# Expert tiles with the first layer's weights stationary and fetched for each tile

**Profiler page.** How to read it: one execution, slowest core, us unless ns; L and a number is a source line. 1 busy time by engine, 2 the same in 40 slices (tenths; PEclk the granted TensorE clock), 3 DMA queues, 4 the chain that set the end, 5 groups by cost and what they waited for, 6 DMA issues and landing times. The chain is left out here.

```text
span 1862.7 us, 27328 instructions
## 1 busy us (share of the span) xinstructions
PE 1630.1 (88%) x9257; PEld 1067.7 (57%) x9258; DVE 959.9 (52%) x1778; ACT 759.0 (41%) x1430; POOL 475.5 (26%) x517
## 2 busy tenths in 40 slices
PE   1799999999999999999999972229999999478998
PEld 0466666666666666666666652216666666345566
DVE  4355556555555555555565656202222222577875
ACT  1355455545554454545544531012222222234554
POOL 1132332333333323332333321330000000653220
PEclk9999999999999999999999995569999999699999
DMA  4100000000000000000000019133333332300000
GB/s 161 31 1 13 1 12 12 12 1 12 12 1 12 12 13 1 12 13 7 7 13 4 1 36 325 38 101 102 115 102 115 104 113 88 118 21 20 23 12 23
DMA packets 66432, 84.81 MB, mean 46 GB/s; under 512 B 7532, under 2 KB 56600, under 8 KB 66328
## 3 DMA queue, kind: packets, MB, share of 16 engines
q1 hardware_dynamic: 63256, 75.02, 12.4%
q0 software_dynamic: 3072, 8.39, 1.4%
HBM read 66.62 MB, written 16.78 MB: 45 GB/s over the span
## 5 line engine op out<-in xcount | busy, mean ns | idle before, releaser
L590 DVE TENSOR_SCALAR_CACHE_REDUCE at_probs<-ps,at_ctx_nmx 128x1024 f32<-128x1024 f32 x256 | 318.6, 1282 | 301.6 <-PE ps L380 301.6
L357 POOL TENSOR_SCALAR at_probs<-at_probs,at_rden 128x1088 f32<-128x1088 f32 x256 | 296.7, 1172 | 164.2 <-DVE at_rden L598 164.2
L532 ACT ACTIVATE at_pt<-ps 128x512 f32<-128x512 f32 x256 | 138.9, 595 | 487.1 <-PE ps L394 487.1
L525 ACT ACTIVATE at_probs<-at_probs,at_nmx 128x1088 f32<-128x1088 f32 x256 | 306.4, 1202 | 7.2 <-DVE at_probs L590 6.8
L394 PEld LDWEIGHTS ps<-ident,at_probs 128*128 128x128 f32 x2048 | 227.2, 141 | 119.1 <-issue 66.1
L394 PE MATMUL ps<-ident,at_probs 128*128 128x128 f32 x2048 | 272.8, 276 | 2.4 <-ACT at_pt L532 2.4
L380 PE MATMUL ps<-at_k_nat,at_q_nat 64*128 64x512 f32 x1024 | 254.4, 615 | 5.8 <-issue 2.6
L415 PE MATMUL ps<-at_pt,at_v_tok 128*64 128x256 f32 x2048 | 249.1, 385 | 0.0
L415 PEld LDWEIGHTS ps<-at_pt,at_v_tok 128*64 128x64 f32 x2048 | 135.8, 136 | 95.0 <-issue 37.7
L604 DVE COPY at_pt<-ps 128x512 f32<-128x512 f32 x256 | 164.4, 684 | 48.4 <-PE ps L394 48.4
L352 POOL COPY at_probs<-at_s_ctx 128x128 f32<-128x128 f32 x128 | 37.0, 289 | 541.1 <-PE ps L400 396.0
(11 more groups left out here) (225 smaller groups left out, 1938.8 us busy)
## 6 DMA issues: line engine op xcount, KB each, us to landing
ex_b1r<-in_L_ffn_b SPq DMA_DIRECT2D x40, 512.0 KB, 3.8
ex_w<-in_L_ffn_w SPq DMA_DIRECT2D x16, 1024.0 KB, 12.8
slot_rows<-zero SPq DMA_DIRECT2D x1, 5120.0 KB, 16.5
ex_rows<-slot_rows SPq DMA_DIRECT2D x40, 128.0 KB, 2.1
ex_b2r<-in_L_ffn_b SPq DMA_DIRECT2D x40, 128.0 KB, 2.9
slot_results<-ex_y SPq DMA_DIRECT2D x40, 128.0 KB, 2.7
at_w_pair<-in_L_xattn_Wkv SPq DMA_DIRECT2D x32, 128.0 KB, 2.4
x_sb<-in_x SPq DMA_DIRECT2D x1, 2048.0 KB, 9.0
```

The lines of the kernel that those rows point to most:

```text
L357: nc.gpsimd.tensor_scalar(cols, cols, rden[:, g % SLOTS, h:h + 1], 1.0, ALU.mult, ALU.mult).then_inc(normed, 1)
L525: nc.scalar.activation(cols, cols, ACT.Exp, bias=nmx[:, s, h:h + 1], scale=-1.0, accum_out=den[:, s, h:h + 1]).then_inc(exp_done, 1)
L532: nc.scalar.activation(pt[:, (m // 2) % 2, 0, 4 * i:4 * i + 4, (m % 2) * P:(m % 2) * P + P], ps[:, TB + i, :].rearrange("p (c q) -> p c q" ...
L590: nc.vector.tensor_scalar(probs[:, s, token_cols(h)], psf[:, 1024 * h:1024 * h + TOK], -1.0, ctx_nmx[:, t // 4, c:c + 1], ALU.mult, ALU.mi ...
```

**Timings so far.**

| what | before |
|---|---|
| median of three runs (lowest to highest) | 1864.43 us (1863.17 to 1864.98) |
| the profiled execution, time and span | 1864.47 us, 1862.7 us |
| TensorE busy over the span | 1630.1 us (88%) |
| DMA traffic over the span | 84.81 MB |
| expert stage, 1280 to 1560 us: TensorE busy in each 40 us | 39.05 to 39.25 us |
| granted TensorE clock there | 1.00 |
| DMA share there | 0.32 to 0.36, 101 to 114 GB/s |

**Computes.**

```python
residual = x
xn = (x - mu) * jax.lax.rsqrt(var + LN_EPS) * gamma + beta
probs = jax.nn.softmax(jnp.einsum('bld,de->ble', xn, gate_w), axis=-1)
w, idx = jax.lax.top_k(probs, TOP_K)                      # TOP_K = 2, E = 8
w = w / jnp.sum(w, axis=-1, keepdims=True)
cw = jnp.sum(w[..., None] * jax.nn.one_hot(idx, E, dtype=x.dtype), axis=2)
h = jax.nn.gelu(jnp.einsum('bld,edh->eblh', xn, w1) + b1[:, None, None, :], approximate=False)   # w1: 8 x 256 x 1024
out_e = jnp.einsum('eblh,ehd->ebld', h, w2) + b2[:, None, None, :]                               # w2: 8 x 1024 x 256
output = jnp.einsum('ble,ebld->bld', cw, out_e)
return output + residual
```

**Modification.** The first layer's operands are exchanged: 128x128 blocks of w1 are stationary and the turned rows move, 128 columns at a time, so the hidden tile comes out with the hidden index on the partitions. Its transposes and their copies are gone. b1 is loaded once, turned, and given to Gelu as its bias by partition; Gelu reads PSUM and writes the second layer's stationary operand, in eight instructions per tile. w1 is no longer kept in SBUF: SyncE fetches the tile's expert's 1 MB into one of two buffers, in the place where it loaded b1. The second layer has two PSUM banks. There are 39 tiles instead of 40, the most that the padding can need. In TensorE's step the first layer of s+1 comes first, then the rows of s+2, then the second layer of s.

```diff
--- before.py
+++ after.py
@@ -20,7 +20,7 @@
 KCH = TPB + 1
 FF = 1024
 E = 8
-SLOT_TILES = 2 * (TILES + E // 2)
+SLOT_TILES = 2 * TILES + E - 1
 ROUND = 12582912.0
 LEAD = 8
@@ -802,29 +802,32 @@
 def expert_tiles(nc, a, ident, ps, gamma, beta, slots, results, tile_expert, weights):
-    w1, w2, w_loaded = weights
+    w2, w_loaded = weights
     with ExitStack() as ctx:
         sb = lambda n, s, dt=F32: ctx.enter_context(nc.sbuf_tensor(f"ex_{n}", s, dt))
         sem = lambda n: ctx.enter_context(nc.semaphore(f"ex_{n}"))
         FC = FF // P
         rows = sb("rows", [P, 2, D])
-        b1r = sb("b1r", [P, 2, FF])
+        b1r = sb("b1r", [E * FC, P])
+        b1t = sb("b1t", [P, E * FC])
         b2r = sb("b2r", [P, 2, D])
         xt = sb("xt", [P, 2, DC, P])
-        hid = sb("hid", [P, 2, FF])
         hid_t = sb("hid_t", [P, 2, FC, P])
         y = sb("y", [P, 2, D])
-        rows_loaded, b1_loaded, b2_loaded, stored = ([sem(f"{n}{j}") for j in range(2)]
-                                                     for n in ("rows_loaded", "b1_loaded", "b2_loaded", "stored"))
-        x_turned, x_evac, h_done, h_biased, h_act = (sem(n) for n in ("x_turned", "x_evac", "h_done", "h_biased", "h_act"))
-        g_turned, g_evac_act, g_evac_dve, y_done, y_biased = (sem(n) for n in ("g_turned", "g_evac_act", "g_evac_dve", "y_done", "y_biased"))
-        XB, HB, TB, YB = 0, 1, 5, 7
+        w1s = sb("w1s", [P, 2, DC * FF])
+        rows_loaded, w1_loaded, b2_loaded, stored = ([sem(f"{n}{j}") for j in range(2)]
+                                                     for n in ("rows_loaded", "w1_loaded", "b2_loaded", "stored"))
+        b1_loaded, b1_turned, b1_ready = sem("b1_loaded"), sem("b1_turned"), sem("b1_ready")
+        x_turned, x_evac, h_done, h_act, y_done, y_biased = (sem(n) for n in (
+            "x_turned", "x_evac", "h_done", "h_act", "y_done", "y_biased"))
+        XB, HB, YB = 0, 2, 6
         NT = SLOT_TILES
+        LAST = NT - 1
         block = ctx.enter_context(nc.Block())
         @block.sync
         def _(sp):
-            for s in rows_loaded + b1_loaded + b2_loaded + stored:
+            for s in rows_loaded + w1_loaded + b2_loaded + stored:
                 sp.sem_inc(s, LEAD)
             def load(s, j, store):
@@ -832,28 +835,31 @@
                 sp.wait_ge(x_turned, s - 1 + LEAD)
                 sp.dma_start(rows[:, j, :], slots[ds(s * P, P), :]).then_inc(rows_loaded[j], 16)
-                sp.wait_ge(h_biased, s - 1 + LEAD)
-                sp.dma_start(b1r[:, j, :], a["L0_ffn_b1"][ds(e, 1), :].partition_broadcast(P)).then_inc(b1_loaded[j], 16)
+                sp.wait_ge(h_done, s * 2 - 2 + LEAD)
+                sp.dma_start(w1s[:, j, :].rearrange("p (c h) -> p c h", c=DC),
+                             a["L0_ffn_w1"][ds(e, 1), :, :].rearrange("e (c p) h -> p (e c) h", p=P)).then_inc(w1_loaded[j], 16)
                 sp.wait_ge(y_biased, s - 1 + LEAD)
                 sp.dma_start(b2r[:, j, :], a["L0_ffn_b2"][ds(e, 1), :].partition_broadcast(P)).then_inc(b2_loaded[j], 16)
                 if store:
                     sp.dma_start(results[ds((s - 2) * P, P), :], y[:, j, :]).then_inc(stored[j], 16)
+            sp.dma_start(b1r[:], a["L0_ffn_b1"].rearrange("e (f p) -> (e f) p", p=P)).then_inc(b1_loaded, 16)
             for j in range(2):
                 load(j, j, False)
-            with sp.Fori(1, NT // 2) as u:
+            with sp.Fori(1, LAST // 2) as u:
                 for j in range(2):
                     load(u * 2 + j, j, True)
+            load(LAST, 0, True)
+            for s in (LAST - 1, LAST):
+                sp.wait_ge(y_biased, s + 1 + LEAD)
+                sp.dma_start(results[s * P:(s + 1) * P, :], y[:, s % 2, :]).then_inc(stored[s % 2], 16)
             for j in range(2):
-                sp.wait_ge(y_biased, NT - 1 + j + LEAD)
-                sp.dma_start(results[(NT - 2 + j) * P:(NT - 1 + j) * P, :], y[:, j, :]).then_inc(stored[j], 16)
-            for j in range(2):
-                sp.wait_ge(stored[j], NT // 2 * 16 + LEAD)
+                sp.wait_ge(stored[j], (NT + 1 - j) // 2 * 16 + LEAD)
         @block.tensor
         def _(pe):
-            for s in (x_turned, h_done, g_turned, y_done):
+            for s in (x_turned, h_done, y_done):
                 pe.sem_inc(s, LEAD)
             def turn_rows(s, u, j):
@@ -863,127 +869,98 @@
                     mm = nc.tensor.transpose(ps[:, XB, c * P:(c + 1) * P], rows[:, j, c * P:(c + 1) * P], ident[:])
                 mm.then_inc(x_turned, 1)
-            def first_layer(s, j):
-                e = pe.value_load(tile_expert[0:1, ds(s, 1)], min_val=0, max_val=E - 1)
+            def first_layer(s, u, j):
+                pe.wait_ge(w1_loaded[j], (u + 1) * 16 + LEAD)
                 pe.wait_ge(x_evac, s * DC + DC + LEAD)
-                pe.wait_ge(h_biased, s - 1 + LEAD)
-                for nb in range(2):
+                pe.wait_ge(h_act, (s - 1) * FC + LEAD)
+                for f in range(FC):
                     for c in range(DC):
-                        mm = nc.tensor.matmul(ps[:, HB + 2 * j + nb, :], xt[:, j, c, :],
-                                              w1[:, ds(e * (DC * FF) + (c * FF + nb * 512), 512)],
+                        mm = nc.tensor.matmul(ps[:, HB + 2 * j + f // 4, (f % 4) * P:(f % 4) * P + P],
+                                              w1s[:, j, c * FF + f * P:c * FF + f * P + P], xt[:, j, c, :],
                                               start=(c == 0), stop=(c == DC - 1))
-                mm.then_inc(h_done, 1)
-            def turn_hidden(s, j):
-                pe.wait_ge(h_act, s + 1 + LEAD)
-                pe.wait_ge(g_evac_act, s + LEAD)
-                pe.wait_ge(g_evac_dve, s + LEAD)
-                for f in range(FC):
-                    mm = nc.tensor.transpose(ps[:, TB + f // 4, (f % 4) * P:(f % 4) * P + P],
-                                             hid[:, j, f * P:(f + 1) * P], ident[:])
                     if f % 4 == 3:
-                        mm.then_inc(g_turned, 1)
+                        mm.then_inc(h_done, 1)
             def second_layer(s, j):
                 e = pe.value_load(tile_expert[0:1, ds(s, 1)], min_val=0, max_val=E - 1)
-                pe.wait_ge(g_evac_act, s + 1 + LEAD)
-                pe.wait_ge(g_evac_dve, s + 1 + LEAD)
-                pe.wait_ge(y_biased, s + LEAD)
+                pe.wait_ge(h_act, s * FC + FC + LEAD)
+                pe.wait_ge(y_biased, s - 1 + LEAD)
                 for f in range(FC):
-                    mm = nc.tensor.matmul(ps[:, YB, 0:D], hid_t[:, j, f, :], w2[:, ds(e * (FC * D) + f * D, D)],
+                    mm = nc.tensor.matmul(ps[:, YB + j, 0:D], hid_t[:, j, f, :], w2[:, ds(e * (FC * D) + f * D, D)],
                                           start=(f == 0), stop=(f == FC - 1))
                 mm.then_inc(y_done, 1)
             def step(s, j, nxt):
                 if nxt:
-                    turn_rows(*nxt)
-                turn_hidden(s, j)
-                if nxt:
-                    first_layer(nxt[0], nxt[2])
+                    first_layer(*nxt[:3])
+                    turn_rows(nxt[0] + 1, *nxt[3:])
                 second_layer(s, j)
+            pe.wait_ge(b1_loaded, 16)
+            nc.tensor.transpose(ps[:, XB + 1, 0:E * FC], b1r[:, :], ident[0:E * FC, 0:E * FC]).then_inc(b1_turned, 1)
             turn_rows(0, 0, 0)
-            pe.wait_ge(w_loaded, 32 * E)
-            first_layer(0, 0)
-            with pe.Fori(0, NT // 2 - 1) as u:
-                step(u * 2, 0, (u * 2 + 1, u, 1))
-                step(u * 2 + 1, 1, (u * 2 + 2, u + 1, 0))
-            step(NT - 2, 0, (NT - 1, NT // 2 - 1, 1))
-            step(NT - 1, 1, None)
+            first_layer(0, 0, 0)
+            turn_rows(1, 0, 1)
+            pe.wait_ge(w_loaded, 16 * E)
+            with pe.Fori(0, LAST // 2 - 1) as u:
+                step(u * 2, 0, (u * 2 + 1, u, 1, u + 1, 0))
+                step(u * 2 + 1, 1, (u * 2 + 2, u + 1, 0, u + 1, 1))
+            step(LAST - 2, 0, (LAST - 1, LAST // 2 - 1, 1, LAST // 2, 0))
+            first_layer(LAST, LAST // 2, 0)
+            second_layer(LAST - 1, 1)
+            second_layer(LAST, 0)
         @block.scalar
         def _(act):
-            for s in (x_evac, h_act, g_evac_act):
+            for s in (x_evac, h_act):
                 act.sem_inc(s, LEAD)
             def rows_out(s, j):
                 act.wait_ge(x_turned, s + 1 + LEAD)
-                act.wait_ge(h_done, s - 1 + LEAD)
+                act.wait_ge(h_done, s * 2 - 2 + LEAD)
                 for c in range(DC):
                     nc.scalar.activation(xt[:, j, c, :], ps[:, XB, c * P:(c + 1) * P], ACT.Identity,
                                          bias=beta[:, c:c + 1], scale=gamma[:, c:c + 1]).then_inc(x_evac, 1)
             def gelu(s, j):
-                act.wait_ge(h_biased, s + 1 + LEAD)
```

(73 more changed lines are left out.)

**Estimate beforehand.** The prediction took the expert stage as bound by TensorE, with the weights' fetch not quite hidden: 40 x 8.4 = 336 us becomes 39 x 8.2 = 320 us, and with the start about 20 to 22 us are saved: 1843 us, 8 in 10 between 1816 and 1862.

**Effect.** New time over old: 1.0284, so slower.

The changed kernel takes 1917.97 us, the median of four runs (1914.54 to 1920.90), against 1864.70 us for the kernel before (four runs, 1863.17 to 1866.82). The ratio is 1.0284, with a 95% interval from 1.0259 to 1.0310: slower by about 53 us. The profiled execution has a span of 1919.2 us, 56.5 us more than before.

A forecast was written before the change was run, and what follows sets the result against it.

The forecast's parts named there:

- TensorE at about 7.5 us a tile: Expert stage: without eight transposes (1.04 us) and the 0.19 us wait, TensorE needs about 7.5 us a tile, not 8.4 us.
- 8.2 us with the fetch of the weights: Expert stage: the weights' fetch does not quite hide, so a tile takes about 8.2 us, not 7.5.
- 0.19 us wait for the turned rows: TensorE's step in the expert stage: this wait goes from each tile, beside eight transposes of 1.04 us.
- The first layer was put at 3.6 to 4.2 us: Expert stage: 32 records of 128 columns with 32 stationary loads replace eight records of 3.70 us.
- The 1 MB was to land in 5.5 us: Weights' fetch: landing time reckoned between 512 KB in 3.8 us and 2 MB in 9.0 us.
- the fetch would not quite hide: SyncE's order: weights issue 3.4 us after the b2 addition starts, land 5.5 us later; one 7.5 us step lies between.
- 7.5 and 8.9 us: Expert stage: two steps take 8.9 us, b2 addition to weights landed, plus one 7.5 us step; about 8.2 us a tile.
- 1815 us forecast for a hidden fetch: Whole kernel: about 1815 us, were the weights' fetch hidden, instead of 1843 us.
- the stage's ends: Expert stage's start: about 2 us longer wait for weights; the first tile's exposed bias, Gelu and transposes, about 6 us, go.
- strongest way to slower: First layer: 190 ns stationary loads do not overlap 128-column matmuls; 6.1 us, tile 9.6 us, kernel about 1900 us; slower 0.12.

**Why the prediction was wrong.**

The forecast was 1843 us with TensorE at about 7.5 us a tile, and 8.2 us with the fetch of the weights; the kernel took 1918 us, at 10.4 us a tile. The main cause is that the rows of a tile now come too late for the place at which TensorE turns them. With the rows' load alone issued a tile earlier the same kernel takes 1843.5 us: 74.4 us of the time, more than the whole loss of 53 us, hang on that one load.

**The step that failed.** The forecast took the 0.19 us wait for the turned rows out of each tile and put nothing in its place. It followed SyncE's order for the weights and not for the rows, which stand in the same order directly in front of them. SyncE issues both behind the b2 load, which waits for the b2 addition at the end of a step. Before, rows so issued were turned at the start of the next step. From the start of the addition that released SyncE to the issue were 2.9 us, they landed 2.1 us later, and the step that hid this lasted 8.4 us. The change turns the rows of a tile further on, so the issue falls into the very step that needs them, and only the first layer of 3.73 us lies in between. The issue comes 2.42 us after the start of the addition, the landing takes 2.2 us, and TensorE stands for 1.50 us on average (1.4 to 1.8 us).

**What the wait drags along.** Three costs make up most of what lies between the forecast's 7.5 us a tile and the measured 10.4 us. The wait itself is 1.50 us. Behind it TensorE reads the expert's number for the second layer, which no queued matmul covers any more: 0.66 us; with that read ahead of the wait the gap is 0.0 and the kernel takes 1882.4 us. And after these pauses the clock falls to 1.2 GHz in one tile in four, where the second layer takes 5.2 to 5.4 us; on average it takes 4.12 us instead of 3.62 us. The pauses stand in every tile and are about as long where the clock stays at 2.4 GHz, so what singles out the fourth tile stays open; with the rows issued a tile earlier these pauses and the half clock are both gone from the same stretch of the profiled execution, though TensorE then waits 1.2 to 2.2 us for the weights in every second step. The forecast had none of the three.

**What was right.** The first layer was put at 3.6 to 4.2 us with 128-column matmuls, and measures 3.73 us. The 1 MB was to land in 5.5 us, and takes 5.0 us, or 5.4 us once the rows are issued early. That the fetch would not quite hide is also right, though it can't be seen in the changed kernel. There, a fetch of 32 KB in place of the megabyte changes nothing (1916.3 us), because the late rows leave the weights time enough. With the rows issued a tile earlier the fetch binds as forecast, in every second step: steps of 7.34 us alternate with steps of 8.6 to 9.6 us, 8.1 us a tile on average, where 7.5 and 8.9 us were forecast, 8.2 us a tile. With the fetch cut to 32 KB as well the kernel takes 1809.1 us, near the 1815 us forecast for a hidden fetch; that nearness is partly luck. A tile takes 7.24 us there instead of 7.5 us, 10 us less over the stage. But the forecast also took 6 us off and put 2 us on for the stage's ends, and nothing came of these: 40 tiles of 8.43 us less 39 of 7.24 us are 55 us, all that this run saves.

**The rivals.** The forecast's strongest way to slower was that stationary loads would not overlap with short matmuls. It was put at 6.1 us for the first layer and about 1900 us for the kernel; 6.1 us are the 32 loads alone, and with 3.6 us of matmuls that do not overlap them it would have been 9.7 us. That the kernel came out near 1900 us is chance. The trace shows that they do overlap: each load lasts 192 ns, yet 32 pairs take 3.73 us, 0.117 us each, against 0.113 us for half of a 256-column record of the second layer, which has half as many loads for its columns. The Trainium skill, on the page "TensorE: Matmul & The Clock Gate", section "Part 3: Packing small matmuls — row/col tiling", says that weight loads overlap with matmuls in flight only when their row groups differ; these loads all use the 128 rows, and they do overlap, so here the measurement decides. (The same section also names a background weight buffer as a reason to pull a load ahead, which fits.) That the fetch's traffic or ScalarE's eight Gelus and table loads are the loss is refuted by two runs: the small fetch changes nothing by itself, and with the rows issued early and the small fetch TensorE is busy 40.00 of 40 us beside the same table loads.

**The two orders together.** Moving the turning behind the second layer, with the loads as late as the change has them, also removes the wait and gives 1862.7 us; the first layer then waits 1.07 us per tile for the copies of the turned rows. So it is neither order alone, but the late load meeting the early use.

**What to carry to other kernels.**

When a change moves a use earlier in a step, follow the load of every operand, not only of the new one, back through the order in which its queue issues it: a load that waits behind another operand's semaphore has the deadline of its own use and the release of the other's. The Trainium skill says on the page "DMA: Bandwidth & Descriptors", section "Rules for kernel authors", to issue a DMA early and wait for it late; here one load issued a tile earlier was worth 74 us. And price a small wait on the bounding engine with what it uncovers: here 1.50 us of waiting cost another 1.2 us a tile, 0.66 us in a bared register read and 0.50 us in a slower second layer, mostly by a halved clock.

**What the runs showed of the hardware.**

- A pause of 1.07 us per step of 8.6 to 8.9 us, in the run that turns the rows last, left the granted clock at 1.00 in all seven stretches of 40 us from 1280 us on. In the changed kernel every tile has a pause of 1.4 to 1.8 us, two short transposes and another 0.62 us; the clock fell to 0.50 behind them for about 3.4 us in 7 of 27 tiles. With the rows issued a tile earlier, waits of 1.2 to 2.2 us for the weights in every second step left it at 1.00 in the profiled execution of 1836.8 us; the other three, 7 to 9 us longer, have a mean clock of 0.944 to 0.949 over the span instead of 0.952, so it may have fallen there.
- A 128 KB load issued 0.7 us behind a 1 MB load landed after 4.9 us (median, the run that issues the rows a tile earlier), against 2.2 us when it was issued ahead of it; it cost nothing, since a tile lay in between.
- The releaser that the trace names can be a coincidence: of 24.8 us in front of the first layer 17.7 us were put down to ScalarE, and all of it went when the fetch was cut to 32 KB.
